# A coupled-oscillator scan on one core: the recovery sum moved to VectorE, waits in another order, a second bank for half of the products

## The chip, the core and the metric

One core of one Trainium2 chip runs the whole program. The metric is the device time of one execution in microseconds. The engines are TensorE (PE, with its weight loads PEld), VectorE (DVE), ScalarE (ACT), GpSimd (POOL) and SyncE (SP, which issues the DMAs). They run side by side, each through its own list of instructions in order, and meet only through semaphores.

## The reference

The input `x` has 16 sequences of 256 time steps of 512 values, `cond` 16 rows of 512, `coupling` is 512 x 512 and `bias` 512. The state `(q, p)` starts as `(cond, cond)`. Each time step `t` makes one Runge-Kutta step of four stages:

```
dq = q - q**3/3 - p + x[:, t] + tanh(q) @ coupling.T + bias
dp = 0.08 * (q + 0.7 - 0.8 * p)
q_next, p_next = clip(rk4(q, p), -20, 20)
```

The output is `x + trace of q`. The steps follow one another and so do the four stages of each, so there are 1024 stages one behind the other, each with a tanh and a product with the 512 x 512 matrix for 16 columns.

## The kernel before

The 512 values lie as 4 groups (`J`) of 128 partitions, the 16 sequences in the free dimension, so a state tile is 128 x 64 (`[P, J, B]`), and a *half* `h` is two groups, 128 x 32. In place of `p` a scaled recovery `r` is kept, and every sum of a stage that does not need the newest `q` is written as a *base* of earlier values. The tanh is split into an fp16 part and a residual, the matrix into `w_hi` and `w_lo`.

One stage `n = 4 * step + k` goes round like this:

- `close_large` (L487) on VectorE forms `rough` of one half from the large product, `pre` and the stage's factor. ScalarE takes the fp16 tanh of it (`t_hilo`, L296), and TensorE starts the 16 small products (`small`, L236) of the next stage with it.
- `close_small` (L493) adds the small product: the state `q_ps` (or `q_raw` behind the fourth stage). ScalarE takes its exact tanh into `tf_ps` (L299) and its square `sq` (L303).
- `split_tanh` (L456) on VectorE forms the residual for each half and marks it with a second, short instruction that reads the accumulator; then TensorE may start the 16 large products (`large`, L241; they need both residuals, the second from the fifth product on).
- `cubic` (L466) writes `a_ps`, `prepare` (L476) makes `pre` from it and the stage's base, and then `close_large` comes again.

The first eight large products belong to half 0, their end is `coupled[0]`; the other eight to half 1, `coupled[1]`. TensorE's small products of half 0 wait for `q_ready[0]`, since `close_small` still reads the bank `g_ps[0]`.

The list of each engine is written out by hand. In stage 0 of a step VectorE first clips the state (`clip_q`, L450, to `q_all`), and makes `base0_up` (`first_base`) from it and POOL's `e0`. The recovery for the next step is a chain: ScalarE makes `q1_v` (stage 1), `y_q` and `y_r` (stage 2); POOL adds `yi`, `rz` and, with VectorE's `v2`, `rv` (stage 2 to 3); ScalarE makes `q3_v` behind the cubic of stage 3, POOL adds `r_new = rv + q3_v` and clips it to `r0` (L401), from which it forms `e0 = hd + r0`. The base of stage 3 is `base3 = Q2_SHARE * q + z` with POOL's `z = b3 + q1_x`, where ScalarE makes `b3 = e3 / 3` and `q1_x = q / 3`, both in stage 1.

Fillers, once in a chunk of 8 steps (32 chunks): `turn_y` (4 transposes of the last chunk's `q`, step 0), `give_y` (step 1, one 128 x 128 piece in each stage, ahead of `close_large`: output = turned `q` + `x`), `turn_x` (step 2) and `take_x` (step 3, one 128 x 128 piece on ScalarE at the end of each stage's list: the drive `hd` of the next chunk).

Where the code waits twice ahead of one instruction, as in

```
dve.wait_ge(coupled[h], n + 1)
dve.wait_ge(pre_ready, n + 1)
dve.scalar_tensor_tensor(half(rough, h), ...)
```

one of the waits is the instruction's own and the other stands in the trace as an instruction of VectorE's queue (DVEq, `EVENT_SEMAPHORE`, with the line of the wait).

Of the kernel before, what the change touches and what calls it, by code (L numbers as in the profile page):

```python
# [64 lines left out]
def build(nc, x, cond, coupling, bias, out):  # L65
# [14 lines left out]
    with ctx:  # L80
# [22 lines left out]
        q_bounds = sb("q_bounds", [P, 2])  # L103
# [96 lines left out]
        def _(pe):  # L200
# [15 lines left out]
            def turn_x(c, j):  # L216
                if j == 0:
                    pe.wait_ge(x_in[c % 3], 16 * (c // 3 + 1))
                    if c > 0:
                        pe.wait_ge(hd_ready, J * c)  # L220
                pe.transpose(x_ps[:, j * P:(j + 1) * P], x_nat[c % 3][:, j * P:(j + 1) * P],
                             ident[:, :]).then_inc(x_turned, 1)

            def turn_y(c, j):
                if j == 0:
                    pe.wait_ge(q_clipped, CH * (c + 1) + 1)
                    if c > 0:
                        pe.wait_ge(y_ready, J * c)
                pe.transpose(y_ps[:, j * P:(j + 1) * P], q_all[c % 2][:, j, :, :].rearrange("p t b -> p (t b)"), ident[:, :]).then_inc(y_turned, 1)
# [44 lines left out]
        def _(act):  # L274
# [6 lines left out]
            def take_x(c, j):  # L281
                if j == 0:
                    act.wait_ge(x_turned, J * (c + 1))
                act.activation(hd[c % 2][:, :, j, :], x_ps[:, j * P:(j + 1) * P].rearrange("p (t b) -> p t b", t=CH),
# [21 lines left out]
            for step in range(T):  # L306
# [3 lines left out]
                if step > 0:  # L310
                    act.wait_ge(q3_v_ready, step)
# [6 lines left out]
                if s == 3 and c + 1 < NCH:  # L318
                    take_x(c + 1, 0)
# [9 lines left out]
                if s == 3 and c + 1 < NCH:  # L329
# [6 lines left out]
                if s == 3 and c + 1 < NCH:  # L336
# [7 lines left out]
                if s == 3 and c + 1 < NCH:  # L344
# [60 lines left out]
        def _(dve):  # L405
# [86 lines left out]

            def close_small(n, k, step, h):  # L493
# [66 lines left out]
```

## Time and profile before

| | |
|---|---|
| median of 3 runs | 1734.58 us (1734.18 to 1735.31) |
| profiled execution | 1733.69 us, of it span 1731.6 us |
| busy: DVE, ACT, POOL | 1421.2 us (82%), 1129.7 us (65%), 1121.5 us (65%) |
| busy: PE, PEld | 1162.8 us (67%), 1014.5 us (59%) |
| granted TensorE clock | 1.000 over the span |

The span is the time from the first to the last instruction of the trace. Busy time is the union of an engine's instructions; the end of a DVE or ACT instruction overlaps the start of the next where neither waits for the other, so start-to-start distances say more than durations.

### The profile page before, as it was taken

Reading aid. Unit: us, or ns where it says so; the run is one execution under the profiler, and the core shown is the slowest. Engines: PE = TensorE matmul, PEld = TensorE weight load, DVE = VectorE, ACT = ScalarE, POOL = GpSimd, SP = SyncE. Lnnn points to the kernel's source line nnn. Section 1 sums busy time; section 2 is a strip of 40 time slices with the busy share of each in tenths; the row PEclk is TensorE's granted clock in tenths of the full one; section 3 lists DMA queues with packets and bytes.
Section 4 is the critical chain, followed back from the end, with each engine's and each line's share of the span. In section 5 each row is a group of like instructions: output and inputs, shape, how many; then the busy total and the mean of one; then the engine's idle time right before and its main releaser. Section 6 shows DMA issues by size and latency. Waiting matters only on the chain.

```text
span 1731.6 us, 96311 instructions
## 1 busy us (share of the span) xinstructions
PE 1162.8 (67%) x33045; PEld 1014.5 (59%) x33045; DVE 1421.2 (82%) x11429; ACT 1129.7 (65%) x7808; POOL 1121.5 (65%) x3586
## 2 busy tenths in 40 slices
PE   4666666666666666666666666666666666666665
PEld 3655655555555565655555555556555555655655
DVE  7888888888888888888888888888888888888887
ACT  3666666666666666666666666666666666666665
POOL 3666666666666666666666666666666666666665
DMA  1000000000000000000000000000000000000000
GB/s 45 4 16 15 16 16 4 16 16 16 15 5 15 16 16 16 16 3 16 15 16 16 4 16 16 16 16 16 4 16 16 16 16 4 16 15 16 10 9 9
DMA packets 9761, 24.01 MB, mean 14 GB/s; under 512 B 548, under 2 KB 552, under 8 KB 9272
## 3 DMA queue, kind: packets, MB, share of 16 engines
q1 hardware_dynamic: 9272, 17.86, 4.0%
q8 instruction: 262, 4.29, 1.0%
q14 instruction: 227, 1.86, 0.3%
HBM read 9.47 MB, written 8.39 MB: 10 GB/s over the span
## 4 chain that ended last, share of the span: by engine, by line
DVE 44%; ACT 30%; POOL 12%; issue 11%; PE 2%; DVEq 1%; DMA 0%; POOLq 0%
ACT t_hilo L296 14%; DVE t_hilo L458 12%; DVE pre L481 7%; DVE rough L490 7%; DVE tf_ps L473 7%; POOL r L401 5%; ACT q_v L291 4%; ACT tf_ps L299 4%; POOL e L358 4%; POOL r_new L358 4%; DVE base_up L464 3%; ACT q_m L291 3%; ACT b L291 2%; DVE t_lo_top L458 2%; ACT q_x L291 2%
## 5 line engine op out<-in xcount | busy, mean ns | idle before, releaser
L236 PE MATMUL g_ps<-t_hilo,w_lo 128*128 128x16 f16 x16384 | 590.7, 174 | 542.5 <-ACT t_hilo L296 520.2
L236 PEld LDWEIGHTS g_ps<-t_hilo,w_lo 128*128 128x128 f16 x16384 | 523.5, 104 | 670.5 <-ACT t_hilo L296 665.1
L296 ACT ACTIVATE t_hilo<-rough 128x32 f16<-128x32 f32 x2048 | 359.4, 222 | 395.5 <-DVE rough L490 391.0
L241 PE MATMUL g_ps<-t_hilo,w_hi 128*128 128x32 f16 x16384 | 610.6, 188 | 2.1 <-DVE t_lo_top L458 0.9
L241 PEld LDWEIGHTS g_ps<-t_hilo,w_hi 128*128 128x128 f16 x16384 | 518.7, 104 | 21.1 <-DVE t_lo_top L458 2.7
L458 DVE CUSTOM_DVE_ANT_1 t_hilo<-tf_ps,t_hilo 128x32 f16<-128x32 f32 x2048 | 308.7, 188 | 128.2 <-ACT tf_ps L299 99.1
L490 DVE SCALAR_TENSOR_TENSOR rough<-g_ps,pre 128x32 f32<-128x32 f32 x2048 | 304.1, 187 | 77.6 <-issue 4.3
L498 DVE SCALAR_TENSOR_TENSOR q_ps<-g_ps,rough 128x32 f32<-128x32 f32 x1536 | 235.1, 197 | 3.9 <-issue 3.5
L299 ACT ACTIVATE tf_ps<-q_ps 128x32 f32<-128x32 f32 x1536 | 205.6, 181 | 3.3 <-DVE q_ps L498 2.7
L481 DVE SCALAR_TENSOR_TENSOR pre<-tf_ps,base 128x64 f32<-128x64 f32 x768 | 172.0, 224 | 27.7 <-DVE tf_ps L473 1.5
L358 POOL TENSOR_TENSOR r_new<-rv,q_v 128x64 f32<-128x64 f32 x255 | 81.5, 320 | 169.5 <-ACT q_v L291 169.5
L358 POOL TENSOR_TENSOR yi<-y_q,y_r 128x64 f32<-128x64 f32 x255 | 81.9, 321 | 144.8 <-ACT y_r L291 144.8
L473 DVE SCALAR_TENSOR_TENSOR tf_ps<-sq,q_ps 128x64 f32<-128x64 f32 x768 | 173.1, 225 | 0.0
L458 DVE DVE_READ_ACCUMULATOR2_ANT t_lo_top<- 128x1 f32 x2048 | 169.9, 83 | 0.5
L303 ACT ACTIVATE sq<-q_ps 128x64 f32<-128x64 f32 x768 | 168.7, 220 | 0.0
L291 ACT ACTIVATE q_v<-q_ps 128x64 f32<-128x64 f32 x511 | 116.1, 227 | 77.7 <-DVE tf_ps L473 77.7
L358 POOL TENSOR_TENSOR base<-b,q_m 128x64 f32<-128x64 f32 x256 | 81.8, 320 | 117.4 <-ACT q_m L291 115.2
L401 POOL TENSOR_SCALAR r<-r_new,r_bounds 128x64 f32<-128x64 f32 x255 | 100.3, 393 | 26.6
L291 ACT ACTIVATE q_m<-q_ps 128x64 f32<-128x64 f32 x256 | 57.4, 224 | 77.0 <-DVE tf_ps L473 77.0
L358 POOL TENSOR_TENSOR base<-q_all,e 128x64 f32<-128x64 f32 x255 | 91.2, 358 | 22.7 <-DVE q_all L453 3.5
L358 POOL TENSOR_TENSOR rv<-rz,v 128x64 f32<-128x64 f32 x255 | 81.7, 320 | 37.1 <-POOL rz L358 0.9
L453 DVE TENSOR_SCALAR q_all<-q_raw,q_bounds 128x64 f32<-128x64 f32 x256 | 80.9, 316 | 28.5 <-DVE q_raw L498 1.0
(73 smaller groups left out, 1870.3 us busy)
## 6 DMA issues: line engine op xcount, KB each, us to landing
x_nat<-in_x SPq DMA_DIRECT2D x32, 256.0 KB
out<-y_nat SPq DMA_DIRECT2D x32, 256.0 KB
c_nat<-in_L_cond_coupling SPq DMA_DIRECT2D x1, 1024.0 KB, 5.6
cond_nat<-in_cond SPq DMA_DIRECT2D x1, 32.0 KB, 5.2
bias_nat<-in_L_cond_bias SPq DMA_DIRECT2D x1, 2.0 KB
```

The costliest lines, as they stand in the source:

```text
L236: return pe.matmul(g_ps[j // HJ][:, j % HJ, 1, :], w_lo[:, k, j * P:(j + 1) * P], t_hilo[n % 2][:, k, 0, :], start=(j % HJ == 0 and k == 0 ...
L241: return pe.matmul(g_ps[j // HJ][:, j % HJ, :, :], w_hi[:, k, j * P:(j + 1) * P], t_hilo[n % 2][:, k, :, :], start=False, stop=(k == J - 1 ...
L291: return act.activation(dst, src, ACT.Copy, scale=by)
L296: act.activation(t_hi(n, h), half(rough, h), ACT.Tanh, scale=one_over_s).then_inc(th_ready[h], 1)
L299: act.activation(half(tf_ps, h), half(q_raw, h) if k == 0 else half(q_ps, h), ACT.Tanh, scale=one_over_s).then_inc(tf_ready[h], 1)
L358: pool.tensor_tensor(dst, a, b, ALU.add).then_inc(ready, 1)
L401: pool.tensor_scalar(r0, r_new, r_bounds[:, 0:1], r_bounds[:, 1:2], ALU.min, ALU.max).then_inc(r_clipped, 1)
L458: dve.tensor_tensor_reduce(t_lo(n, h), half(tf_ps, h), t_hi(n, h), LO, 0.0, ALU.subtract, ALU.max, t_lo_top[:, h:h + 1]).then_inc(tl_ready ...
L473: ins = dve.scalar_tensor_tensor(a_ps, sq, -LAST_EDGE if k == K - 1 else -3.0, q_ps, ALU.add, ALU.mult)
L481: dve.scalar_tensor_tensor(pre, a_ps, LAST_CUBE if k == K - 1 else -H * G_TIMES[k] / 3.0, on, ALU.mult, ALU.add).then_inc(pre_ready, 1)
L490: dve.scalar_tensor_tensor(half(rough, h), g_ps[h][:, :, 0, :], G_TIMES[k], half(pre, h), ALU.mult, ALU.add).then_inc(rough_ready[h], 1)
L498: dve.scalar_tensor_tensor(dst, g_ps[h][:, :, 1, :], G_TIMES[k] / LO, half(rough, h), ALU.mult, ALU.add).then_inc(q_ready[h], 1)
```

## The change

- `r_new` becomes one VectorE instruction in stage 3 (`with_q`: `R_GAIN[4] * q + rv`), between `cubic` and `prepare`, waiting for `rv_ready`. ScalarE's `q3_v` and POOL's add are gone. `v2` moves from behind `base3` to between `cubic` and `prepare` of stage 2.
- `z` changes engines: POOL adds `eq = e3 + q1_c`, ScalarE makes `z = THIRD * eq` in stage 2, ahead of `y_q` and `y_r`. ScalarE's `q1_x` becomes `q1_c` (scale 1), its `b3` in stage 1 is gone.
- `close_large` waits for `pre_ready` first and for half 0 only; `prepare` of stage 0 waits for `base0_up_ready` first and `a_ready` second.
- Half 0 of the products gets a second bank, taken in turn; its small products no longer wait for `q_ready[0]`. To make room, the two transposing banks become one (`xy_ps`), with waits between `turn_x`, `turn_y`, `take_x` and `give_y`.
- The clip of `q` becomes a `scalar_tensor_tensor` with one scalar operand (`q_top`) and a tile of lower bounds (`q_least`).
- `turn_x` and `take_x` move one step later (steps 3 and 4). `give_y` stands at the start of stages 1 to 3 of step 1 and of stage 1 of step 2, ahead of `split_tanh`.

```diff
+        g_banks = [[ps("g_ps0"), ps("g_ps0_odd")], [ps("g_ps1")]]
...
+        def g_ps(n, h):
+            return g_banks[h][n % len(g_banks[h])][:, 0:F].rearrange("p (j part b) -> p j part b", j=HJ, part=2)
...
-        x_ps, y_ps = ps("x_ps"), ps("y_ps")
+        xy_ps = ps("xy_ps")
...
             def turn_x(c, j):
                 if j == 0:
                     pe.wait_ge(x_in[c % 3], 16 * (c // 3 + 1))
-                    if c > 0:
-                        pe.wait_ge(hd_ready, J * c)
+                    if c > 1:
+                        pe.wait_ge(y_ready, J * (c - 1))
...
             def turn_y(c, j):
                 if j == 0:
                     pe.wait_ge(q_clipped, CH * (c + 1) + 1)
-                    if c > 0:
+                    pe.wait_ge(hd_ready, J * min(c + 2, NCH))
+                    if c == NCH - 1:
                         pe.wait_ge(y_ready, J * c)
...
                     for jh in range(2):
-                        if kh == 0:
+                        if kh == 0 and jh == 1:
                             pe.wait_ge(q_ready[jh], n + 1)
...
-                    if s == 2 and c + 1 < NCH:
+                    if s == 3 and c + 1 < NCH:
                         turn_x(c + 1, k)
...
                 if step > 0:
-                    act.wait_ge(q3_v_ready, step)
+                    act.wait_ge(rn_ready, step)
                 square(q_ps, q_raw)
...
-                scaled(t["q1_x"], q_ps, THIRD).then_inc(q1_x_ready, 1)
+                scaled(t["q1_c"], q_ps, 1.0).then_inc(q1_c_ready, 1)
                 scaled(t["q1_v"], q_ps, R_GAIN[2]).then_inc(q1_v_ready, 1)
-                act.wait_ge(e3_ready, step + 1)
-                scaled(t["b3"], t["e3"], THIRD).then_inc(b3_ready, 1)
-                if s == 3 and c + 1 < NCH:
+                if s == 4 and c + 1 < NCH:
                     take_x(c + 1, 1)
...
                 tanhs(n + 2, 2)
                 square(sq, q_ps)
+                act.wait_ge(eq_ready, step + 1)
+                scaled(t["z"], t["eq"], THIRD).then_inc(z_ready, 1)
                 scaled(t["y_q"], q0_of(step), R_GAIN[1]).then_inc(y_q_ready, 1)
                 scaled(t["y_r"], r0, R_GAIN[0]).then_inc(y_r_ready, 1)
...
-                if step + 1 < T:
-                    act.wait_ge(a_ready, n + 4)
-                    scaled(t["q3_v"], q_ps, R_GAIN[4]).then_inc(q3_v_ready, 1)
...
-                pool.wait_ge(q1_x_ready, m)
-                pool.wait_ge(b3_ready, m)
-                add(t["z"], t["b3"], t["q1_x"], z_ready)
+                pool.wait_ge(e3_ready, m)
+                pool.wait_ge(q1_c_ready, m)
+                add(t["eq"], t["e3"], t["q1_c"], eq_ready)
...
-                    pool.wait_ge(q3_v_ready, m)
-                    pool.wait_ge(rv_ready, m)
-                    add(r_new, t["rv"], t["q3_v"], rn_ready)
...
+            link(dve.tensor_scalar(q_least, cond_ps, 0.0, None, ALU.mult))
+            link(dve.tensor_scalar(q_least, q_least, q_top[:, 0:1], None, ALU.subtract))
...
-                dve.tensor_scalar(q0_of(step), q_raw, q_bounds[:, 0:1], q_bounds[:, 1:2], ALU.min,
-                                  ALU.max).then_inc(q_clipped, 1)
+                dve.scalar_tensor_tensor(q0_of(step), q_raw, q_top[:, 0:1], q_least, ALU.min,
+                                         ALU.max).then_inc(q_clipped, 1)
...
             def prepare(n, k, step):
-                dve.wait_ge(a_ready, n + 1)
+                dve.wait_ge(base0_up_ready if k == 0 else a_ready, step + 1 if k == 0 else n + 1)
...
-                dve.wait_ge(ready, step + 1)
+                dve.wait_ge(a_ready if k == 0 else ready, n + 1 if k == 0 else step + 1)
...
             def close_large(n, k, h):
+                if h == 0:
+                    dve.wait_ge(pre_ready, n + 1)
                 dve.wait_ge(coupled[h], n + 1)
-                dve.wait_ge(pre_ready, n + 1)
...
+                    if c > 0 and s == 1 and k > 0:
+                        give_y(c - 1, k - 1)
+                    if c > 0 and s == 2 and k == 1:
+                        give_y(c - 1, J - 1)
                     split_tanh(n, 0)
                     split_tanh(n, 1)
                     cubic(n, k, step)
                     if k == 0:
                         first_base(step)
+                    if k == 2 and step + 1 < T:
+                        dve.wait_ge(q1_v_ready, step + 1)
+                        with_q(t["v2"], R_GAIN[3], t["q1_v"], v2_ready)
+                    if k == 3 and step + 1 < T:
+                        dve.wait_ge(rv_ready, step + 1)
+                        with_q(r_new, R_GAIN[4], t["rv"], rn_ready)
                     prepare(n, k, step)
                     if k == 2:
                         dve.wait_ge(z_ready, step + 1)
                         with_q(t["base3"], Q2_SHARE, t["z"], base_ready[3])
-                        if step + 1 < T:
-                            dve.wait_ge(q1_v_ready, step + 1)
-                            with_q(t["v2"], R_GAIN[3], t["q1_v"], v2_ready)
-                    if s == 1 and c > 0:
-                        give_y(c - 1, k)
```

## Rows read from the trace of the kernel before

**Rows 1.** The page's part 4: the chain that ended last, by line.

```profile
ACT t_hilo L296 14%; DVE t_hilo L458 12%; DVE pre L481 7%; DVE rough L490 7%; DVE tf_ps L473 7%; POOL r L401 5%; ACT q_v L291 4%; ACT tf_ps L299 4%; POOL e L358 4%; POOL r_new L358 4%; DVE base_up L464 3%; ACT q_m L291 3%; ACT b L291 2%; DVE t_lo_top L458 2%; ACT q_x L291 2%
```

**Rows 2.** Chain of waits in order of time, stage 0 (start, us, what).

```profile
802.56 0.24 DVE base_up L464
...
802.83 0.02 DVEq L480
...
802.89 0.23 DVE pre L481
...
803.22 0.20 DVE rough L490
```

**Rows 3.** Timeline of VectorE, stages 2, 3 and 0 (start, us, instruction).

```profile
806.18 0.21 DVE L485 SCALAR_TENSOR_TENSOR v<-q_ps,q_v 128x64 f32<-128x64 f32 x1
806.31 0.28 DVE L490 SCALAR_TENSOR_TENSOR rough<-g_ps,pre 128x32 f32<-128x32 f32 x2
...
806.99 0.19 DVE L458 CUSTOM_DVE_ANT_1 t_hilo<-tf_ps,t_hilo 128x32 f16<-128x32 f32 x1 [0.17 <-ACT tf_ps L299]
...
807.22 0.22 DVE L473 SCALAR_TENSOR_TENSOR tf_ps<-sq,q_ps 128x64 f32<-128x64 f32 x1
807.48 0.22 DVE L481 SCALAR_TENSOR_TENSOR pre<-tf_ps,base 128x64 f32<-128x64 f32 x1
807.80 0.31 DVE L490 SCALAR_TENSOR_TENSOR rough<-g_ps,pre 128x32 f32<-128x32 f32 x2
...
808.45 0.31 DVE L453 TENSOR_SCALAR q_all<-q_raw,q_bounds 128x64 f32<-128x64 f32 x1
...
809.69 0.30 DVE L490 SCALAR_TENSOR_TENSOR rough<-g_ps,pre 128x32 f32<-128x32 f32 x2
```

**Rows 4.** Groups of instructions by line, VectorE (count, busy us, mean ns).

```profile
L453 DVE TENSOR_SCALAR q_all<-q_raw,q_bounds 128x64 f32<-128x64 f32 x256 | 80.9, 316 | 28.5 <-DVE q_raw L498 1.0
L464 DVE SCALAR_TENSOR_TENSOR base_up<-q_all,e 128x64 f32<-128x64 f32 x255 | 57.7, 226 | 0.7 <-issue 0.7
```

**Rows 5.** Timeline around the products of stages 3 and 0.

```profile
806.52 0.23 ACT L296 ACTIVATE t_hilo<-rough 128x32 f16<-128x32 f32 x1 [0.62 <-DVE rough L490]
...
806.84 0.51 PEld L236 LDWEIGHTS g_ps<-t_hilo,w_lo 128*128 128x128 f16 x16 [0.64 <-ACT t_hilo L296]
...
807.30 0.59 PE L241 MATMUL g_ps<-t_hilo,w_hi 128*128 128x32 f16 x16
...
808.79 0.08 DVE L458 DVE_READ_ACCUMULATOR2_ANT t_lo_top<- 128x1 f32 x1
...
808.92 0.51 PEld L241 LDWEIGHTS g_ps<-t_hilo,w_hi 128*128 128x128 f16 x16
```

**Rows 6.** Timeline of ScalarE in stage 2.

```profile
805.39 0.22 ACT L303 ACTIVATE sq<-q_ps 128x64 f32<-128x64 f32 x1
805.50 0.26 ACT L291 ACTIVATE y_q<-q_all 128x64 f32<-128x64 f32 x1
805.64 0.26 ACT L291 ACTIVATE y_r<-r 128x64 f32<-128x64 f32 x1
```

**Rows 7.** Timeline of POOL, stages 2 to 3.

```profile
804.76 0.32 POOL L358 TENSOR_TENSOR base<-b,q_m 128x64 f32<-128x64 f32 x1 [0.40 <-ACT q_m L291]
...
805.98 0.32 POOL L358 TENSOR_TENSOR yi<-y_q,y_r 128x64 f32<-128x64 f32 x1 [0.53 <-ACT y_r L291]
...
806.84 0.32 POOL L358 TENSOR_TENSOR rv<-rz,v 128x64 f32<-128x64 f32 x1
```

**Rows 8.** Timeline of VectorE in a step with `give_y`.

```profile
987.39 0.31 DVE L490 SCALAR_TENSOR_TENSOR rough<-g_ps,pre 128x32 f32<-128x32 f32 x2
...
992.48 0.34 DVE L507 SCALAR_TENSOR_TENSOR y_nat<-y_ps,inv_s,x_nat 128x128 f32<-128x128 f32 x1
...
994.30 0.18 DVE L490 SCALAR_TENSOR_TENSOR rough<-g_ps,pre 128x32 f32<-128x32 f32 x1
```

**Rows 9.** Timeline of ScalarE: one `take_x`.

```profile
1004.27 0.38 ACT L284 ACTIVATE hd<-x_ps,bias_h 128x128 f32<-128x128 f32 x1
```

More of the change, by code:

```diff
@@ L102, in build @@
         scales = sb("scales", [P, 2])
-        q_bounds = sb("q_bounds", [P, 2])
+        q_top = sb("q_top", [P, 1])
+        q_least = sb("q_least", [P, J, B])[:, :, :]
         r_bounds = sb("r_bounds", [P, 2])
@@ L124, in build @@
         r_new = sb("r_new", [P, J, B])[:, :, :]
-        names = ("m_r", "e_r", "y_r", "m_q", "y_q", "e0", "e2", "base0", "base0_up", "lz", "base1", "b2", "base2", "e3", "b3",
-                 "yi", "rz", "rv", "q1_m", "q1_v", "q1_x", "q3_v", "v2", "z", "base3")
+        names = ("m_r", "e_r", "y_r", "m_q", "y_q", "e0", "e2", "base0", "base0_up", "lz", "base1", "b2", "base2", "e3", "eq",
+                 "yi", "rz", "rv", "q1_m", "q1_v", "q1_c", "v2", "z", "base3")
         t = {name: sb(name, [P, J, B])[:, :, :] for name in names}
-        g_ps = [ps(f"g_ps{h}")[:, 0:F].rearrange("p (j part b) -> p j part b", j=HJ, part=2) for h in range(2)]
+        g_banks = [[ps("g_ps0"), ps("g_ps0_odd")], [ps("g_ps1")]]
         tf_bank, q_bank = ps("tf_ps", 2), ps("q_ps", 2)
@@ L154, in build @@
         m_r_ready, e_r_ready, y_r_ready = sem("m_r_ready"), sem("e_r_ready"), sem("y_r_ready")
-        m_q_ready, y_q_ready, b3_ready = sem("m_q_ready"), sem("y_q_ready"), sem("b3_ready")
-        q3_v_ready, z_ready, base0_up_ready = sem("q3_v_ready"), sem("z_ready"), sem("base0_up_ready")
-        q1_m_ready, q1_v_ready, q1_x_ready = sem("q1_m_ready"), sem("q1_v_ready"), sem("q1_x_ready")
+        m_q_ready, y_q_ready, eq_ready = sem("m_q_ready"), sem("y_q_ready"), sem("eq_ready")
+        z_ready, base0_up_ready = sem("z_ready"), sem("base0_up_ready")
+        q1_m_ready, q1_v_ready, q1_c_ready = sem("q1_m_ready"), sem("q1_v_ready"), sem("q1_c_ready")
         e0_ready, e2_ready, lz_ready, b2_ready, e3_ready = (sem(f"{n}_ready") for n in ("e0", "e2", "lz", "b2", "e3"))
@@ L226, in turn_y @@
                     pe.wait_ge(q_clipped, CH * (c + 1) + 1)
-                    if c > 0:
+                    pe.wait_ge(hd_ready, J * min(c + 2, NCH))
+                    if c == NCH - 1:
                         pe.wait_ge(y_ready, J * c)
-                pe.transpose(y_ps[:, j * P:(j + 1) * P], q_all[c % 2][:, j, :, :].rearrange("p t b -> p (t b)"), ident[:, :]).then_inc(y_turned, 1)
+                pe.transpose(xy_ps[:, j * P:(j + 1) * P], q_all[c % 2][:, j, :, :].rearrange("p t b -> p (t b)"),
+                             ident[:, :]).then_inc(y_turned, 1)
             for j in range(J):
@@ L235, in small @@
             def small(n, j, k):
-                return pe.matmul(g_ps[j // HJ][:, j % HJ, 1, :], w_lo[:, k, j * P:(j + 1) * P],
+                return pe.matmul(g_ps(n, j // HJ)[:, j % HJ, 1, :], w_lo[:, k, j * P:(j + 1) * P],
                                  t_hilo[n % 2][:, k, 0, :], start=(j % HJ == 0 and k == 0), stop=False,
@@ L240, in large @@
             def large(n, j, k):
-                return pe.matmul(g_ps[j // HJ][:, j % HJ, :, :], w_hi[:, k, j * P:(j + 1) * P],
+                return pe.matmul(g_ps(n, j // HJ)[:, j % HJ, :, :], w_hi[:, k, j * P:(j + 1) * P],
                                  t_hilo[n % 2][:, k, :, :], start=False, stop=(k == J - 1), skip_group_check=True)
@@ L283, in take_x @@
                     act.wait_ge(x_turned, J * (c + 1))
[L284 removed]
+                act.activation(hd[c % 2][:, :, j, :], xy_ps[:, j * P:(j + 1) * P].rearrange("p (t b) -> p t b", t=CH),
                                ACT.Identity, bias=bias_h[:, j:j + 1], scale=s_h).then_inc(hd_ready, 1)
@@ L324, in _ @@
                 scaled(t["q1_m"], q_ps, TWICE_R2[2]).then_inc(q1_m_ready, 1)
-                scaled(t["q1_x"], q_ps, THIRD).then_inc(q1_x_ready, 1)
+                scaled(t["q1_c"], q_ps, 1.0).then_inc(q1_c_ready, 1)
                 scaled(t["q1_v"], q_ps, R_GAIN[2]).then_inc(q1_v_ready, 1)
-                act.wait_ge(e3_ready, step + 1)
-                scaled(t["b3"], t["e3"], THIRD).then_inc(b3_ready, 1)
-                if s == 3 and c + 1 < NCH:
+                if s == 4 and c + 1 < NCH:
                     take_x(c + 1, 1)
@@ L333, in _ @@
                 square(sq, q_ps)
+                act.wait_ge(eq_ready, step + 1)
+                scaled(t["z"], t["eq"], THIRD).then_inc(z_ready, 1)
                 scaled(t["y_q"], q0_of(step), R_GAIN[1]).then_inc(y_q_ready, 1)
                 scaled(t["y_r"], r0, R_GAIN[0]).then_inc(y_r_ready, 1)
-                if s == 3 and c + 1 < NCH:
+                if s == 4 and c + 1 < NCH:
                     take_x(c + 1, 2)
@@ L340, in _ @@
                 square(sq, q_ps)
-                if step + 1 < T:
-                    act.wait_ge(a_ready, n + 4)
-                    scaled(t["q3_v"], q_ps, R_GAIN[4]).then_inc(q3_v_ready, 1)
-                if s == 3 and c + 1 < NCH:
+                if s == 4 and c + 1 < NCH:
                     take_x(c + 1, 3)
@@ L424, in _ @@
             link(dve.tensor_scalar(scales[:, 1:2], s_up[:, :], H, None, ALU.mult))
-            link(dve.tensor_scalar(q_bounds[:, 0:1], s_up[:, :], CLAMP, None, ALU.mult))
-            link(dve.tensor_scalar(q_bounds[:, 1:2], s_up[:, :], -CLAMP, None, ALU.mult))
+            link(dve.tensor_scalar(q_top[:, :], s_up[:, :], CLAMP, None, ALU.mult))
             link(dve.tensor_scalar(r_bounds[:, 0:1], s_up[:, :], H * (CLAMP + P0), None, ALU.mult))
@@ L487, in close_large @@
             def close_large(n, k, h):
+                if h == 0:
+                    dve.wait_ge(pre_ready, n + 1)
                 dve.wait_ge(coupled[h], n + 1)
-                dve.wait_ge(pre_ready, n + 1)
-                dve.scalar_tensor_tensor(half(rough, h), g_ps[h][:, :, 0, :], G_TIMES[k], half(pre, h),
+                dve.scalar_tensor_tensor(half(rough, h), g_ps(n, h)[:, :, 0, :], G_TIMES[k], half(pre, h),
                                          ALU.mult, ALU.add).then_inc(rough_ready[h], 1)
@@ L497, in close_small @@
                 dst = half(q_raw, h) if k == K - 1 else half(q_ps, h)
-                dve.scalar_tensor_tensor(dst, g_ps[h][:, :, 1, :], G_TIMES[k] / LO, half(rough, h), ALU.mult,
+                dve.scalar_tensor_tensor(dst, g_ps(n, h)[:, :, 1, :], G_TIMES[k] / LO, half(rough, h), ALU.mult,
                                          ALU.add).then_inc(q_ready[h], 1)
@@ L506, in give_y @@
                 cols = slice(j * P, (j + 1) * P)
-                dve.scalar_tensor_tensor(y_nat[c % 2][:, cols], y_ps[:, cols], inv_s[:, 0:1], x_nat[c % 3][:, cols],
+                dve.scalar_tensor_tensor(y_nat[c % 2][:, cols], xy_ps[:, cols], inv_s[:, 0:1], x_nat[c % 3][:, cols],
                                          ALU.mult, ALU.add).then_inc(y_ready, 1)
```

4 lines of the change are left out of this document (2 added, 2 removed).

## The prediction, made before the changed kernel was run

> **What bounds the kernel now.** First the chain of waits [rows 1]: no TensorE line is among its large ones. It runs rough, fp16 tanh, exact tanh, residual, cubic, `pre`, rough, in every stage, and a second strand joins it: `q_v`, POOL's `r_new`, the clip of `r`, `e`, then VectorE's `base_up`. So the end is set by the latency of one round of a stage, not by a busy engine; VectorE's 82% are many short instructions that mostly wait for each other. Second the same chain in order of time in stage 0 [rows 2]: `base_up` ends at 802.80, a wait that stands alone in VectorE's queue runs at 802.83, `pre` starts at 802.89; and `pre` (802.89 + 0.23) is followed by rough at 803.22. Each of these hand-overs takes 0.10 us. Third the timeline of VectorE [rows 3]: the cubic of stage 3 ends at 807.22 + 0.22 = 807.44 and `pre` starts at 807.48, 0.03 to 0.04 later. That is the same kind of hand-over, from one VectorE instruction to the next, but here the late semaphore is the one that the instruction waits for itself. The reader is to see that difference: a late semaphore costs 0.10 when its wait is the separate one, 0.03 when it is the instruction's own, so 0.07 by the order of two waits. In the code the first of two waits goes with the instruction and the second becomes the separate one (`pre` waits for `a_ready` first, rough for `coupled` first).
>
> An ordinary step goes from 803.22 [rows 2] to 809.69 [rows 3]: 6.47 us. 256 of them are 1656 us; the rest of the span of 1731.6 is set-up and tail, fillers, and scattered stalls, which I leave as they are.
>
> **The change part by part.** I follow one step by these rows.
>
> *Stage 0* (807.80 to 809.69, 1.89 us). Removed: 0.07 between `base_up` and `pre` and 0.07 between `pre` and rough, as their late waits become the instructions' own. The clip (808.45) is one instruction of 0.316 us with two scalar operands. An instruction overlaps the end of the one before by some 0.08 us where it need not wait (`v`, 0.21 long, is followed by rough after 0.13), so the clip holds VectorE for 0.23. The new form has no row; it lies between the two-scalar clip and `base_up`, the same kind of instruction without a scalar operand, 0.226 us [rows 4]. Halfway is 0.27 us, which holds the engine 0.19 to 0.20; bounds 0.14 and 0.23. I take -0.03. The second half of rough comes 0.01 sooner, as products are not late there. These gains need `e0` out of the way: in [rows 1] the strand `q_v`, `r_new`, `r`, `e` ends on `base_up`, so with the old recovery a faster clip would have bought nothing. With `r_new` ahead of `pre` in stage 3 POOL's clip starts some 0.5 us sooner (below), so `e0` has about 0.4 us to spare. Sum: -0.18. If the cover is gone, that is if `e0` is as late as now, the whole -0.18 goes.
>
> *Stage 1.* `pre` to rough gets 0.07 shorter by VectorE's own wait, but now the separate wait is that for `coupled[0]`, so the products may be last. Taken from the stage whose rows I have [rows 5, 3]: the first fp16 tanh ends at 806.75, the weights of the small products load at 806.84. A load whose wait is its own starts 0.05 after the mark: the first residual's mark ends at 808.87 and the large products load at 808.92. So without the wait for `q_ready[0]` the small products start at 806.80, 0.04 sooner. The large ones then meet the residuals: the second mark starts with the cubic at 807.22 and ends at 807.30, so the fifth large product is free at 807.35. The 16 large products last from 807.30 to 807.89 in the row, their starts 0.027 apart, so the eighth ends at 807.89 - 8 x 0.027 = 807.67; with the fifth 0.03 sooner than in the row, at 807.64. Plus the 0.10 of a separate wait: rough at 807.74 to 807.75, against 807.73 by `pre` and 807.80 now. I take -0.05; bounds -0.07 (products early enough) and 0. The second half's products end 0.03 sooner as well, at 807.86, and rough's second half starts then 0.14 behind the first, where it was 0.12; so the exact tanh of the second half and the square come about 0.03 later in the next stage.
>
> *Stages 2 and 3 together.* In stage 2 the row from `v` to rough [rows 3] is 0.13 us that nothing else fills: `v2` stands last there. In the gap between cubic and `pre` (0.26 start to start, of which an instruction that waits for nothing takes 0.13, as `v` does) it is hidden. With the two waits and the earlier products stage 2 alone would be some 0.12 shorter. `r_new` in stage 3 falls into the same gap and would be hidden too. But it waits for `rv`, and `rv` gets later. Follow it from the square of stage 2 [rows 6], 805.39, now 805.42 for the reason above: `z` stands ahead of `y_q`, 0.10 after the square, and each copy from SBUF holds ScalarE 0.14 to 0.15 (`y_q` to `y_r`), so `y_r` starts at 805.81 instead of 805.64. POOL's `yi` waits for `y_r` (0.53 us idle ended by it, [rows 7]), and `rv`, 0.86 behind `yi`, moves with it: 807.01 instead of 806.84, end 807.33. VectorE's `r_new` can start at 807.36 or 807.37, 0.13 later `pre` at 807.50, 0.26 later rough at 807.76. Without the wait, stage 3's cubic would start near 807.08 and `r_new` 0.13 later; so `r_new` waits for `rv` some 0.11 to 0.15 us, with `pre`, rough and both halves of the closing queued behind it. What was one wait (on POOL's `r_new`, off VectorE's queue) has become another (on `rv`, in it). Rough at 807.76 against 807.80: -0.04 to -0.05 for both stages. If `rv` were in time, they would give another -0.11. `z` itself: `eq` can follow POOL's `base` (804.76) after 0.28, the distance at which POOL takes the next, and ends at 805.36, `z` is due at 805.52; so ScalarE need not wait there.
>
> What else is moved: ScalarE loses `q3_v` and `b3`, POOL one add; neither stands on the path then. The second bank adds no instruction. SP's list is unchanged; its stores come with `give_y`, which is up to one step later, in a chunk that has 52 us for them. The set-up gains one small instruction, 0.2 us.
>
> One step: -0.18 - 0.05 - 0.05 = -0.28; 256 x 0.28 = -72 us.
>
> *Fillers.* A step with `give_y` lasts 994.30 - 987.39 = 6.91 us [rows 8], 0.44 over an ordinary one, since it stands between `pre` and rough. Its 0.34 us less the 0.08 of overlap is 0.26 of VectorE. The new place, ahead of the residual, is where VectorE waits for the exact tanh: ahead of the residual at 806.99 it is idle for 0.17 [rows 3], which with the 0.08 of overlap makes room for 0.25. It fits to within 0.03, and in stage 3 the wait for `rv` covers the rest. I take 0.03 a step: -0.41 x 31 = -12.7 us; if it were not hidden, 0. `take_x` (0.38 us, [rows 9]) at the end of stage 1's list delays the next tanh; with `b3` gone from there by up to 0.14 less, I take 0.06 x 31 = -1.9 us.
>
> Sum: -72 - 14.6 = -86. The profiled execution is 1733.69, so 1647.5, and the median of the runs shown is 0.9 above it: **1648 us**.
>
> **The Trainium skill against a row.** By "VectorE: DVE Perf Modes", section "The DRAIN you can't avoid", eight chained copies took the same time with a semaphore behind each as with one at the end, so that one should cut the number of VectorE instructions and not of waits. The rows show 0.10 with a separate late wait and 0.03 with an own one [rows 2, 3]; the trace disagrees for this pair. By that rule the order of waits would give 0, by the rows 0.14 in stage 0 and 0.05 in stage 1.
>
> **The rivals.**
>
> 1. *`rv` is in time* (its strand is shorter than I add up, or `r_new` waits for less): the step gains 0.11 more, 28 us: 1648 - 28 = 1620. For it: POOL's times rest on start-to-start distances that could shrink. Against: every link of the strand has a row, and `z` ahead of `y_q` is plain. 0.13.
> 2. *The products come last.* The ends of matmuls in the profile are modelled, and the separate wait is now theirs. Stage 1 gains nothing (+0.05 a step), and the clip gains nothing either where half 0 waits (+0.03 to +0.05): 256 x 0.09 = +23: 1671. Stages 2 and 3 are covered by the wait for `rv` up to 0.11. 0.15.
> 3. *The order of waits gives nothing*, as the 0.07 belongs to the pair of engines or operands and not to the place of the wait. +0.14 in stage 0 and +0.05 in stage 1 are 49 us: 1697. Against it stand [rows 2, 3], two hand-overs of each kind. By the rule above the time would be this one too. 0.04.
> 4. *Slower than before: `z` waits for `eq`.* `z` stands ahead of `y_q` and `y_r` in ScalarE's list, so whatever POOL is late with `eq` goes through `y_r`, `yi`, `rz`, `rv` and `r_new` into VectorE's queue one for one. My sum has `eq` 0.1 us ahead. It decides from where the lateness eats 86 us, 0.34 a step: `eq` ending near 805.8 in these rows, 0.4 later than added up. At 0.4 us of lateness the time is 1648 + 256 x 0.4 = 1750. Against: POOL idles 0.40 ahead of `base` [rows 7]. 0.05.
> 5. *It does nothing*: the gains are eaten by stalls and by the shared transposing bank, 1734. No row speaks for it. 0.02.
>
> The forecast has the remaining 0.61.
>
> **How the numbers follow.** Something under 0.2% (3.5 us) could not be told from no change. Faster by more: forecast and rivals 1 to 3, 0.93; within: 0.02; slower: 0.05. The range takes in the forecast with its bounds (clip 0.14 to 0.23 is -14 to +8 us, stage 1 -5 to +13), rival 1 and rival 2 with a margin: 1616 to 1682, which leaves out about 0.13.
>
> **What would show each step.** In the profile after: between `base_up` and `pre`, and between `pre` and rough in stage 0, 0.26 instead of 0.33 start to start. Clip to first residual 0.19 to 0.20. `v` between cubic and `pre` without moving `pre`. VectorE idle ahead of `r_new` by about 0.1 us, ended by POOL's `rv`, some 25 to 30 us over the span: the plainest sign. Stage lengths about 1.71, 1.45, 1.47 and 1.57. Steps with `give_y` within 0.1 of the others. The prediction is wrong if no such idle time is there, if a separate wait on the products stands ahead of rough in stage 1 longer than 0.1, or if ScalarE idles for `eq`.

## The result, and the profile after

| | before | changed |
|---|---|---|
| median | 1734.38 us (1732.91 to 1735.31) | 1653.36 us (1651.08 to 1653.86) |
| profiled execution, its span | 1733.69, 1731.6 us | 1651.08, 1649.1 us |
| ratio of medians | | 0.9531, 95% interval 0.9515 to 0.9548 |

Forecast were 1648 us and the range 1616 to 1682. On the profiled executions the sum said -86, the runs say -82.6.

The page of the changed kernel, parts 1 and 4:

```profile
PE 1211.1 (73%) x33045; PEld 1035.4 (63%) x33045; DVE 1443.7 (88%) x11685; ACT 1098.1 (67%) x7553; POOL 1024.9 (62%) x3331
...
DVE 67%; ACT 19%; issue 13%; DVEq 0%; DMA 0%; POOL 0%; PE 0%; POOLq 0%
DVE rough L492 14%; ACT t_hilo L302 14%; DVE t_hilo L459 13%; DVE pre L482 12%; DVE tf_ps L474 5%; DVE q_all L454 4%; DVE base_up L465 4%; ACT tf_ps L305 4%; DVE q_raw L500 4%; DVE v L486 3%; DVE y_nat L509 2%; DVE t_lo_top L459 2%; DVE q_ps L500 2%; ACT hd L290 0%; ACT q_m L297 0%
```

POOL's strand `q_v`, `r_new`, `r`, `e` of [rows 1] is gone from the chain, and so are the separate waits of VectorE's queue (DVEq) of [rows 2]: the chain runs through VectorE and two ScalarE lines.

One ordinary step on VectorE (start, us, instruction; answers to [rows 3]):

```profile
877.16 0.19 DVE L492 SCALAR_TENSOR_TENSOR rough<-g_ps_odd,pre 128x32 f32<-128x32 f32 x1
...
877.49 0.18 DVE L500 SCALAR_TENSOR_TENSOR q_raw<-g_ps,rough 128x32 f32<-128x32 f32 x1
877.79 0.28 DVE L454 SCALAR_TENSOR_TENSOR q_all<-q_raw,q_top,q_least 128x64 f32<-128x64 f32 x1
877.99 0.18 DVE L459 CUSTOM_DVE_ANT_1 t_hilo<-tf_ps,t_hilo 128x32 f16<-128x32 f32 x1
...
878.35 0.27 DVE L465 SCALAR_TENSOR_TENSOR base_up<-q_all,e 128x64 f32<-128x64 f32 x1
878.65 0.22 DVE L482 SCALAR_TENSOR_TENSOR pre<-tf_ps,base_up 128x64 f32<-128x64 f32 x1
878.91 0.29 DVE L492 SCALAR_TENSOR_TENSOR rough<-g_ps,pre 128x32 f32<-128x32 f32 x2
...
880.36 0.19 DVE L492 SCALAR_TENSOR_TENSOR rough<-g_ps_odd,pre 128x32 f32<-128x32 f32 x1
880.51 0.19 DVE L492 SCALAR_TENSOR_TENSOR rough<-g_ps,pre 128x32 f32<-128x32 f32 x1
...
881.86 0.33 DVE L492 SCALAR_TENSOR_TENSOR rough<-g_ps,pre 128x32 f32<-128x32 f32 x2
...
882.81 0.23 DVE L474 SCALAR_TENSOR_TENSOR tf_ps<-sq,q_ps 128x64 f32<-128x64 f32 x1
883.01 0.23 DVE L486 SCALAR_TENSOR_TENSOR r_new<-q_ps,rv 128x64 f32<-128x64 f32 x1
883.15 0.22 DVE L482 SCALAR_TENSOR_TENSOR pre<-tf_ps,base 128x64 f32<-128x64 f32 x1
883.40 0.19 DVE L492 SCALAR_TENSOR_TENSOR rough<-g_ps_odd,pre 128x32 f32<-128x32 f32 x1
```

The step is 6.24 us, its stages 1.75, 1.45, 1.50 and 1.54. `pre` starts 0.03 behind the end of `base_up` (878.62 to 878.65), where it was 0.10. Rough starts 0.26 behind the start of `pre`, where it was 0.33.

ScalarE and POOL around the late `rv` in the same step (answers to [rows 6, 7]):

```profile
881.08 0.22 ACT L309 ACTIVATE sq<-q_ps 128x64 f32<-128x64 f32 x1
881.18 0.26 ACT L297 ACTIVATE z<-eq 128x64 f32<-128x64 f32 x1
881.32 0.26 ACT L297 ACTIVATE y_q<-q_all 128x64 f32<-128x64 f32 x1
881.47 0.25 ACT L297 ACTIVATE y_r<-r 128x64 f32<-128x64 f32 x1
```

```profile
878.22 0.32 POOL L361 TENSOR_TENSOR base<-q_all,e 128x64 f32<-128x64 f32 x1 [0.32 <-DVE q_all L454]
...
881.80 0.32 POOL L361 TENSOR_TENSOR yi<-y_q,y_r 128x64 f32<-128x64 f32 x1 [0.76 <-ACT y_r L297]
...
882.66 0.32 POOL L361 TENSOR_TENSOR rv<-rz,v 128x64 f32<-128x64 f32 x1
```

`rv` ends at 882.98 and `r_new` starts at 883.01: it waits for `rv`, and stands 0.20 behind the cubic's start where an instruction that waits for nothing stands at 0.13. So the wait is there, 0.06 to 0.07 us a step, 15 to 18 us over 255 steps. But the sign that the prediction named for it, idle time of VectorE ahead of `r_new`, is not: the groups by line give 1.0 us in the whole span, because idle time is counted from the end of the cubic (883.04), and `r_new` starts before that. Start-to-start distances show such a wait, the idle column hides it.

Groups of instructions by line, VectorE (count, busy us, mean ns; answers to [rows 4]):

```profile
L454 DVE SCALAR_TENSOR_TENSOR q_all<-q_raw,q_top,q_least 128x64 f32<-128x64 f32 x256 | 72.9, 285 | 30.1 <-DVE q_raw L500 1.0
L465 DVE SCALAR_TENSOR_TENSOR base_up<-q_all,e 128x64 f32<-128x64 f32 x255 | 69.0, 271 | 1.0 <-issue 1.0
```

The clip fell from 316 to 285 ns; `base_up`, which nobody touched, rose from 226 to 271.

### The profile page after: what moved, and what is told of

Read it like the earlier page. It is cut to its first block, busy times and chain, and to the rows that moved or that the text cites. A ratio compares the mean times of both kernels' runs of the same rounds, so it can differ in the third digit from the quotient of the medians.

```text
span 1649.1 us, 93755 instructions
## 1 busy us (share of the span) xinstructions
PE 1211.1 (73%) x33045; PEld 1035.4 (63%) x33045; DVE 1443.7 (88%) x11685; ACT 1098.1 (67%) x7553; POOL 1024.9 (62%) x3331
## 4 chain that ended last, share of the span: by engine, by line
DVE 67%; ACT 19%; issue 13%; DVEq 0%; DMA 0%; POOL 0%; PE 0%; POOLq 0%
DVE rough L492 14%; ACT t_hilo L302 14%; DVE t_hilo L459 13%; DVE pre L482 12%; DVE tf_ps L474 5%; DVE q_all L454 4%; DVE base_up L465 4%; ACT tf_ps L305 4%; DVE q_raw L500 4%; DVE v L486 3%; DVE y_nat L509 2%; DVE t_lo_top L459 2%; DVE q_ps L500 2%; ACT hd L290 0%; ACT q_m L297 0%
## 5 line engine op out<-in xcount | busy, mean ns | idle before, releaser
L242 PE MATMUL g_ps<-t_hilo,w_lo 128*128 128x16 f16 x12288 | 553.3, 175 | 194.4 <-ACT t_hilo L302 185.2
L242 PEld LDWEIGHTS g_ps<-t_hilo,w_lo 128*128 128x128 f16 x12288 | 452.6, 105 | 273.0 <-ACT t_hilo L302 266.1
L247 PE MATMUL g_ps<-t_hilo,w_hi 128*128 128x32 f16 x12288 | 506.4, 189 | 1.8 <-DVE t_lo_top L459 0.9
L247 PEld LDWEIGHTS g_ps<-t_hilo,w_hi 128*128 128x128 f16 x12288 | 410.1, 105 | 20.7 <-DVE t_lo_top L459 2.0
L242 PE MATMUL g_ps_odd<-t_hilo,w_lo 128*128 128x16 f16 x4096 | 252.5, 177 | 217.6 <-ACT t_hilo L302 210.8
L242 PEld LDWEIGHTS g_ps_odd<-t_hilo,w_lo 128*128 128x128 f16 x4096 | 188.8, 106 | 294.3 <-ACT t_hilo L302 294.3
L492 DVE SCALAR_TENSOR_TENSOR rough<-g_ps,pre 128x32 f32<-128x32 f32 x1536 | 253.9, 187 | 10.8 <-issue 1.4
L247 PE MATMUL g_ps_odd<-t_hilo,w_hi 128*128 128x32 f16 x4096 | 202.5, 190 | 0.2 <-DVE t_lo_top L459 0.2
L247 PEld LDWEIGHTS g_ps_odd<-t_hilo,w_hi 128*128 128x128 f16 x4096 | 151.7, 106 | 0.5 <-DVE t_lo_top L459 0.3
L492 DVE SCALAR_TENSOR_TENSOR rough<-g_ps_odd,pre 128x32 f32<-128x32 f32 x512 | 98.2, 192 | 24.7 <-DVE pre L482 1.9
```

Source lines behind the costliest of these rows:

```text
L242: return pe.matmul(g_ps(n, j // HJ)[:, j % HJ, 1, :], w_lo[:, k, j * P:(j + 1) * P], t_hilo[n % 2][:, k, 0, :], start=(j % HJ == 0 and k = ...
L247: return pe.matmul(g_ps(n, j // HJ)[:, j % HJ, :, :], w_hi[:, k, j * P:(j + 1) * P], t_hilo[n % 2][:, k, :, :], start=False, stop=(k == J ...
L492: dve.scalar_tensor_tensor(half(rough, h), g_ps(n, h)[:, :, 0, :], G_TIMES[k], half(pre, h), ALU.mult, ALU.add).then_inc(rough_ready[h], 1)
```

## The experiments

All timings are beside the kernel before on the same chip, so the ratio is what compares them. The last column is the difference of the ratio to the control's 0.9535, in us of 1734. The stages are the medians of the distance from rough to rough in the steps without filler (sixth step behind a chunk's first).

| run | edit to the changed kernel | median us | ratio, 95% interval | stages 0, 1, 2, 3 (us) | against changed |
|---|---|---|---|---|---|
| e11_changed_again | none (control) | 1653.39 | 0.9535 [0.9519, 0.9551] | 1.755, 1.453, 1.498, 1.544 | 0 |
| e1_old_wait_order | order of waits put back | 1706.4 | 0.9852 [0.9835, 0.9868] | 1.893, 1.504, 1.504, 1.550 | +55 |
| e2_y_in_stage0 | `y_q`, `y_r` early | 1646.39 | 0.9505 [0.9489, 0.9521] | 1.798, 1.455, 1.500, 1.473 | -5 |
| e3_pool_base_later | `base0` behind `base_up` | 1638.53 | 0.9459 [0.9443, 0.9475] | 1.696, 1.454, 1.500, 1.541 | -13 |
| e4_old_recovery | recovery sum put back | 1646.32 | 0.9504 [0.9488, 0.9520] | 1.796, 1.453, 1.499, 1.473 | -5 |
| e5_y_and_base | e2 and e3 | 1633.98 | 0.9432 [0.9416, 0.9448] | 1.741, 1.452, 1.499, 1.475 | -18 |
| e6_clip_wait | the clip's two waits turned | 1631.82 | 0.9419 [0.9403, 0.9435] | 1.676, 1.456, 1.498, 1.543 | -20 |
| e7_give_y_old | `give_y` at its old place | 1664.87 | 0.9609 [0.9593, 0.9626] | 1.759, 1.455, 1.496, 1.545 | +13 |
| e8_one_bank | one bank, its wait back | 1661.51 | 0.9590 [0.9574, 0.9606] | 1.778, 1.480, 1.507, 1.515 | +10 |
| e9_old_clip | two-scalar clip back | 1658.6 | 0.9565 [0.9549, 0.9581] | 1.777, 1.456, 1.496, 1.538 | +5 |
| e10_best | e2, e3 and e6 | 1613.7 | 0.9306 [0.9290, 0.9321] | 1.663, 1.457, 1.496, 1.475 | -40 |
| e12_best_old_recovery | e10 and e4 | 1643.85 | 0.9491 [0.9475, 0.9506] | 1.797, 1.454, 1.498, 1.473 | -8 |

An interval reaches some 3 us to either side. Differences of 5 us (e2, e4, e9) are therefore at the edge of the noise, and the stages decide there.

**The order of waits.** Theory against the rival that the place of a wait is worth nothing:

```diff
-                if h == 0:
-                    dve.wait_ge(pre_ready, n + 1)
                 dve.wait_ge(coupled[h], n + 1)
+                if h == 0:
+                    dve.wait_ge(pre_ready, n + 1)
```

and the same in `prepare` of stage 0.

> The changed kernel with only the order of the waits put back (in prepare of stage 0 and in close_large of half 0). Theory (a late semaphore costs 0.10 us when its wait is the separate one and 0.03 when it is the instruction's own): stage 0 longer by 0.14, stage 1 by 0.05 to 1.50, stage 3 by 0.07; 0.26 a step, 66 us, so about 1719 us. Rival (the place of the wait is worth nothing): 1653 us as the changed kernel.

Measured +55. Chain of waits in order of time, stage 0 of this run:

```profile
881.61 0.28 DVE base_up L465
881.89 0.03 issue
881.92 0.02 DVEq L481
881.94 0.04 issue
881.98 0.24 DVE pre L482
```

The 0.03 became 0.03 + 0.02 + 0.04 again. Stage 0 grew by 0.14 and stage 1 by 0.05 as said; stages 2 and 3 together grew by 0.01 to 0.02 and not by 0.07. From `pre` to rough both did grow, by 0.06 each (medians of the ordinary steps), but the rest became shorter: the cubics come 0.918 behind the rough before them instead of 0.961 and 0.943, and `r_new` stands 0.173 behind its cubic instead of 0.205. Rough's second half starts 0.107 behind the first in stages 1 and 2 of this run, not 0.144 and 0.139; that this is what brings the cubics and `rv` forward is argued from the rows, not shown by a run.

```diff
-                for h in range(2):
+                for h in (1, 0):
                     dve.wait_ge(q_ready[h], K * step + 1)
```

> The changed kernel with the two waits of the clip of q in the other order: the later half's mark is the instruction's own, the earlier half's the separate one. A place that the change did not touch. Theory (0.07 by the place of the wait): the clip starts 0.03 behind the second half of q_raw instead of 0.10 to 0.11, stage 0 shorter by 0.07 to 1.68, 18 us, about 1635 us. Rival (the gain belongs to the instructions that the change reordered, not to the place of a wait): 1653 us.

Measured -20. Timeline of VectorE, the clip of this run:

```profile
867.46 0.18 DVE L500 SCALAR_TENSOR_TENSOR q_raw<-g_ps,rough 128x32 f32<-128x32 f32 x1
867.67 0.28 DVE L454 SCALAR_TENSOR_TENSOR q_all<-q_raw,q_top,q_least 128x64 f32<-128x64 f32 x1
```

The clip starts 0.03 behind the end of `q_raw`; in the changed kernel it was 877.67 to 877.79, 0.12. A place that the change left alone gives the same 0.07 to 0.08. The rival has fallen twice.

**`rv` and the recovery sum.**

```diff
                 scaled(t["e_r"], r0, TWICE_R2[0] - 1.0).then_inc(e_r_ready, 1)
+                scaled(t["y_q"], q0_of(step), R_GAIN[1]).then_inc(y_q_ready, 1)
+                scaled(t["y_r"], r0, R_GAIN[0]).then_inc(y_r_ready, 1)
```

(and the two lines out of stage 2)

> The changed kernel with ScalarE's y_q and y_r moved from stage 2, behind z, to the end of stage 0's list, so that POOL's rv is ready long before VectorE reaches r_new. Theory (r_new waits for rv, 0.06 us beyond its earliest place): r_new 0.13 behind the cubic instead of 0.19, then the products are last in stage 3, so 0.04 a step less, about 1643 us. Rival (the wait for rv costs nothing, stage 3 is 1.54 long for another reason): 1653 us.

Measured -5. Timeline of VectorE, stage 3 of this run:

```profile
873.17 0.23 DVE L474 SCALAR_TENSOR_TENSOR tf_ps<-sq,q_ps 128x64 f32<-128x64 f32 x1
873.31 0.22 DVE L486 SCALAR_TENSOR_TENSOR r_new<-q_ps,rv 128x64 f32<-128x64 f32 x1
873.45 0.22 DVE L482 SCALAR_TENSOR_TENSOR pre<-tf_ps,base 128x64 f32<-128x64 f32 x1
873.71 0.19 DVE L492 SCALAR_TENSOR_TENSOR rough<-g_ps_odd,pre 128x32 f32<-128x32 f32 x1
873.85 0.19 DVE L492 SCALAR_TENSOR_TENSOR rough<-g_ps,pre 128x32 f32<-128x32 f32 x1
```

`r_new` starts 0.14 behind the cubic, and stage 3 is 0.07 shorter, so `rv` was what held it. But the second half of rough is now 0.14 behind the first (0.11 before this edit): the products set it. The clip needs both halves, and stage 0 gives 0.04 of the 0.07 back. The expectation had only the first half's products in it.

```diff
-                    if k == 3 and step + 1 < T:
-                        dve.wait_ge(rv_ready, step + 1)
-                        with_q(r_new, R_GAIN[4], t["rv"], rn_ready)
...
+                    scaled(t["q3_v"], q_ps, R_GAIN[4]).then_inc(q3_v_ready, 1)
...
+                    add(r_new, t["rv"], t["q3_v"], rn_ready)
```

> The changed kernel with the recovery sum put back: q3_v on ScalarE and r_new as POOL's add, no r_new on VectorE; all else as changed. Theory by distances of the rows: stage 3 shorter by 0.04 as nothing stands between cubic and pre; e0 then ends 1.78 us behind the cubic of stage 3 and base_up starts 0.09 later, but is 0.226 long again as POOL's base starts behind it: 0.00 a step, about 1654 us (1649 to 1660). Rival (the moved sum is what frees stage 0): 0.10 to 0.18 a step lost, 1680 to 1700 us.

Measured -5: with the headline edit taken back the kernel is a little faster. Timeline of VectorE and POOL, stage 0 of this run:

```profile
876.75 0.32 POOL L364 TENSOR_TENSOR e<-hd,r 128x64 f32<-128x64 f32 x1
876.92 0.23 DVE L478 SCALAR_TENSOR_TENSOR tf_ps<-q_ps,q_all 128x64 f32<-128x64 f32 x1
877.10 0.23 DVE L471 SCALAR_TENSOR_TENSOR base_up<-q_all,e 128x64 f32<-128x64 f32 x1
```

`e` (the code's `e0`) ends at 877.07, and `base_up` stands 0.18 behind the cubic instead of 0.14: the late `e0` costs 0.045. But `base_up` takes 0.227 here and 0.271 in the changed kernel, which is as much, and stage 3 has no wait for `rv`. So in this setting the moved sum pays nothing.

> The fastest kernel so far (three edits on the changed one, 1613.7 us) with the recovery sum put back to ScalarE's q3_v and POOL's add. Theory (stage 0 is now so short that the old recovery's e0, ending 1.78 us behind the cubic of stage 3, is late for base_up): base_up waits 0.12 to 0.16 longer, 31 to 41 us: about 1648 us. Rival (the sum's place is worth nothing, as it was with y_q and y_r in time in the changed kernel: 1646.3 against 1646.4): 1614 us.

Measured +32 against e10_best. Timeline of this run, VectorE and POOL, in stage 0:

```profile
931.50 0.32 DVE L461 SCALAR_TENSOR_TENSOR q_all<-q_raw,q_top,q_least 128x64 f32<-128x64 f32 x1
...
931.96 0.22 DVE L479 SCALAR_TENSOR_TENSOR tf_ps<-q_ps,q_all 128x64 f32<-128x64 f32 x1
932.18 0.23 DVE L472 SCALAR_TENSOR_TENSOR base_up<-q_all,e 128x64 f32<-128x64 f32 x1
```

```profile
931.36 0.39 POOL L408 TENSOR_SCALAR r<-r_new,r_bounds 128x64 f32<-128x64 f32 x1
931.83 0.32 POOL L364 TENSOR_TENSOR e<-hd,r 128x64 f32<-128x64 f32 x1
```

`e` ends at 932.15 and `base_up` starts at 932.18, 0.22 behind the cubic instead of 0.13: 0.09 of waiting. The other 0.04 is the clip, 0.32 long instead of 0.28; it runs beside POOL's clip of `r` and ends 0.07 behind it (931.75 to 931.82). So the same edit costs 5 us in one kernel and is worth 32 in the other: it pays only once nothing else in stage 0 is as late as the old `e0`.

**`base_up` and POOL.**

```diff
                 pool.wait_ge(q_clipped, m)
+                pool.wait_ge(base0_up_ready, m)
                 add(t["base0"], q0_of(step), t["e0"], base_ready[0])
```

> The changed kernel with one wait more: POOL's base0 waits until VectorE's base0_up is done, so the two, which now start together behind the clip, no longer run at the same time. Theory (VectorE's base_up is stretched from 0.226 to 0.271 us by POOL's instruction that runs at the same time): base_up back at 0.226, stage 0 shorter by 0.045, 11 us, about 1642 us; POOL's later sums are still in time. Rival (base_up is longer for another reason): base_up stays at 0.271 and the time at 1653 us or above.

Measured -13. Groups by line of this run:

```profile
L466 DVE SCALAR_TENSOR_TENSOR base_up<-q_all,e 128x64 f32<-128x64 f32 x255 | 54.9, 215 | 1.0 <-issue 1.0
```

215 ns instead of 271, and stage 0 at 1.696. In the changed kernel POOL's `base` starts at 878.22, behind the clip and 0.13 ahead of `base_up` (878.35). In the kernel before it started 0.05 after the start of `base_up`, and there POOL's was the longer one (358 ns in the groups by line; 320 in the changed kernel). Timeline of the kernel before:

```profile
802.56 0.23 DVE L464 SCALAR_TENSOR_TENSOR base_up<-q_all,e 128x64 f32<-128x64 f32 x1
802.61 0.36 POOL L358 TENSOR_TENSOR base<-q_all,e 128x64 f32<-128x64 f32 x1
```

The ends tell more than the durations. In 240 steps of the changed kernel `base_up` starts while a sum of POOL's runs, and in all of them it ends 0.08 behind POOL's end, whether that makes it 270 ns long or 380. In 225 steps of the kernel before `base_up` started first, and the median end of POOL's `base` is 0.18 behind `base_up`'s. So the second one is not slowed by a fixed amount: its end hangs on the end of the first. The clip in e12 fits this, 0.075 behind POOL's in the median; in e4, where it would end 0.116 behind anyway, it keeps 0.285. Like `base_up`, the new clip reads two tiles from SBUF (`q_raw` and `q_least`).

> The two earlier edits together: y_q and y_r in stage 0, and POOL's base0 behind base_up. Theory (two separate terms, in stages 3 and 0): stage 3 at 1.47, stage 0 at 1.694 plus the 0.04 that it grew when the second half came late from stage 3, a step 0.08 below the changed kernel, about 1633 us. Rival (POOL starts its sums so late that the gains meet): no better than the base edit alone, 1639 us.

Measured -18, the theory's figure within 1 us; the two terms add up.

**Three further edits, each taken back alone.** The moves of `v2`, `z` and `take_x` were not taken back alone.

```diff
+                    if s == 1 and c > 0:
+                        give_y(c - 1, k)
                     close_large(n, k, 0)
```

> The changed kernel with give_y back at its old place, between pre and close_large in the four stages of step 1. Theory (nothing covers it there, and no longer the 0.07 of a separate wait either): 0.14 in each of three stages and 0.26 in stage 2, 0.68 a step with give_y, 31 of them, 21 us: about 1674 us. Rival (it costs what it cost before, 0.44): 1667 us; if the place is worth nothing, 1653 us.

Measured +13: a step with `give_y` takes 6.72 instead of 6.24, by 0.14, 0.11, 0.20 and 0.02 in its stages. The theory's 0.68 left out that stage 3 has the wait for `rv` as cover. The 0.03 and 0.06 that stages 1 and 2 lack of its figures (0.14, 0.26) are not assigned. The rival's figure, 0.44, was nearer.

```diff
-        g_banks = [[ps("g_ps0"), ps("g_ps0_odd")], [ps("g_ps1")]]
+        g_banks = [[ps("g_ps0")], [ps("g_ps1")]]
...
-                        if kh == 0 and jh == 1:
+                        if kh == 0:
```

> The changed kernel with one bank for half 0 of the products and the wait for q_ready[0] back ahead of its small products. Theory (the small products start 0.035 later, the products are last in stage 1, and the later second half delays the square from which y_r and rv follow): 0.02 to 0.07 a step, 5 to 18 us, about 1663 us. Rival (the bank is worth nothing, since the large products wait for the residuals): 1653 us.

Measured +10: 0.02 to 0.03 in stages 0 and 1, 0.01 in stage 2. Stage 3 is 0.03 shorter, as `r_new` waits that much less for `rv` (0.179 behind the cubic instead of 0.205).

> The changed kernel with the old clip of q (one source, two scalar operands). Theory (the clip holds VectorE 0.228 instead of 0.202 and stands on the path in stage 0): 0.026 a step, 7 us more: 1660 us. Rival (the new form is worth nothing): 1653 us.

Measured +5, 0.022 in stage 0.

**The fastest version.**

> The changed kernel with three edits: y_q and y_r in stage 0, POOL's base0 behind base_up, and the two waits of the clip in the other order. Theory (three terms of different stages): a step 0.15 below the changed kernel, about 1615 us. Rival (the clip's gain is eaten by the next late thing in stage 0, the exact tanh or the products): 1633 us.

Measured 1613.7 us, 0.9306 of the kernel before: 40 us below the changed kernel, all of it in stages 0 (1.663) and 3 (1.475).

## Why the prediction was right, and where it missed

- *What bounds the kernel* (the latency of one round, the place of a late wait 0.07): right, shown by e1 and e6. "VectorE: DVE Perf Modes" of the Trainium skill, section "The DRAIN you can't avoid", has eight copies take the same time with and without semaphores between them; here 55 us hang on the order of two waits (e1), so for late waits the measurement decides against carrying that rule over. Rival 3 has fallen.
- *Stage 0, -0.18*: measured 1.89 to 1.755, -0.13. This is the term that was mis-sized. Both hand-overs gave 0.07, the clip holds the engine 0.20 (877.79 to 877.99) as taken. But the step took `base_up` at its old 0.226, and it became 0.271: clearing `e0` let POOL's `base` start ahead of `base_up` instead of behind it. 256 x 0.045 = 12 us. "Advanced Engine Details and Errata" of the Trainium skill, section "Miscellaneous Facts", says that POOL shares a read and a write interface with VectorE and conflicts with VectorE instructions that have two SBUF inputs; `base_up` has two, and e3 agrees, 271 against 215 ns.
- *"If the cover is gone, the whole -0.18 goes"*: wrong. In e4 `e0` is late again and stage 0 is 1.796, still 0.09 below before: the two hand-overs lie behind `base_up` and are paid whenever it starts. What it said of the clip is right: in e12 the clip waits in the better order, and with the late `e0` stage 0 is no shorter than in e4 (1.797 and 1.796).
- *Stage 1, -0.05*: right, 1.505 to 1.456, with the products last by about 0.02 (`pre` to rough 0.27, 880.09 to 880.36, where it is 0.26 in stage 0), and the second half 0.15 behind.
- *Stages 2 and 3, -0.04 to -0.05*: right together, 1.589 + 1.492 = 3.081 to 1.496 + 1.539 = 3.035; the split, 1.47 and 1.57, was not. `rv` binds, shown by e2, by 0.07 instead of 0.11 to 0.15. Its strand is as long as added up, 1.90 from the square to the end of `rv` (881.08 to 882.98; the sum had 1.91), and `v2` is hidden as said. VectorE's way to `r_new` was mis-sized: in stage 2 rough's second half stands 0.139 behind the first, where it was 0.098 (medians of the ordinary steps), and the cubic of stage 3 comes 0.943 behind rough instead of 0.905. The sum had a later second half in stage 1 alone. A smaller link was missed too: `close_small` of stage 1 waits until ScalarE's `q1_v` has read `q_ps`, and as that separate wait is the last to be met, the first half of `q_ps` starts 0.10 behind the end of `q1_v`, at 880.64 instead of 0.03 behind rough's end (880.55). The second half, for which the square waits too, loses 0.02 at most. No run turned this pair of waits. By the sign that the prediction named (wrong if VectorE has no idle time ahead of `r_new`) it would have failed here, although the wait is there. *That `rv` in time would give "another -0.11"* was too much, as e2's net is 5 us: the second half's products come next.
- *Fillers, -14.6*: a step with `give_y` is as long as any other now (6.24), 0.44 x 31 = -13.6; that with `take_x` 6.28 instead of 6.65, a surplus over an ordinary step of 0.03 instead of 0.18, -4.7. Together -18.
- *The rest*: 256 x 0.23 = 59 and 18 make 77 of the 82.6; some 5 us of scattered stalls less are not assigned, and no run here tells why. That the total comes within 4 us of the sum is partly luck: the steps gave 13 less than the 72 summed, the fillers 3 more, and the stalls, which the sum had left as they were, the 5.
- *Rivals*: 1 has fallen (`rv` is late), and would not have given 28 us. Rival 2 is half right: the products are last in stage 1, but by 0.02. Rivals 4 and 5 did not come: ScalarE idled 0.3 us in all ahead of `z`, and the change is worth 81 us.

## What to carry to other kernels

Where an instruction waits for two marks, give it the one that comes last as its own wait (in this code the first of the two `wait_ge`) and let the other stand alone in the queue; on a chain of short instructions that alone was worth 55 us of 1734 here. Price an edit against what is late next to it: the moved sum, the named heart of this change, cost 5 us in one setting and brought 32 in another. Look for a wait between pipelined instructions in start-to-start distances, not in idle time.

## What the runs showed of the hardware

A VectorE sum of 128 x 64 with two SBUF inputs (`base_up`) takes 215 ns with no POOL instruction beside it (e3) and 271 beside a POOL sum that started first (changed kernel); it then ends 0.08 us behind POOL's end. Where it starts first, POOL's takes 358 (kernel before) instead of 317 to 320. A separate wait in VectorE's queue that is met last costs 0.10 us from mark to start (kernel before, e1), an own one 0.03 (changed kernel); for a weight load with an own wait it was 0.05 (kernel before). The clip takes 316 ns with two per-partition scalar operands (kernel before) and 285 with one and a tile of lower bounds (changed kernel).
